# Fused attention and depthwise convolution on 8 cores: from a hand-placed order to a list scheduler over six shared PSUM banks, with a full f32 convolution

## The edit

The kernel is written anew around the same arithmetic for attention. What differs:

- **Order and banks.** `plan()` gives each job its engine, a duration in us, a due time in steps, what it waits for, and which bank it opens or frees. `Work.order` walks through time and, whenever an engine is free, takes the job with the smallest due time of those whose inputs are ready; the engines' programs follow that static order. Six banks are shared by all tiles, with at most `MOST` open of a kind (3 for scores, 3 for maxima, 3 for projections). `pv` is issued one step at a time, the ring of probabilities has 4 steps, maxima run up to 2 steps ahead (`MAX_LEAD`).
- **Sums.** `DEN_GROUPS` is (8,) for every half: 12 runs of `den` for 30, and 168 additions for 132. DVE takes one of a step's two additions at steps 2, 5, 7 of a half (first image) and 5, 7 (second), 28 in all, and all 14 of the last half; POOL takes 126.
- **Inverses.** The inverted sums are written to a small DRAM tensor and read back, repeated, with one DMA: 3 DMAs for 6 for each half. The last half is inverted in 4 pieces.
- **Convolution.** A block is 4 x 8 pixels x 4 points, 4 blocks to a chunk of 4 rows, each one true-f32 matmul (two instructions) against f32 tents, up to 14 x 18 outputs; sums over all blocks of a channel tile have 6400 columns for 7656 x 3. ACT normalises and repeats the pixels four times in one instruction (`repeat`); the plane's weights, loaded in packed form, are put on in the copy out of the bank (`turn_out`, DVE). `weigh`, `norm_weights`, the rounding and the split are gone. Six windows for a channel tile; its image is stored in two parts.
- **Head.** x and the weights come on SP's queue, the small constants as one DMA on ACT's. The first head group is packed in halves (`packed_first`), 48 smaller DMAs issued from SP and ACT, and its maxima go through the first half of the keys before the second. ACT rounds the normalised image straight from x. The tents are made after the first maxima's copy, due at step 6.
- **Tail.** Of the second image's projection the first half of the queries is due beside the last attention half, and for the second half only head group 2's products wait for the last division (`max(g, 1 ...)` in `plan`).

```diff
-DEN_GROUPS = [(4, 2, 2)] * 5 + [(4, 4)] * 3 + [(4, 2, 2)] * 2 + [(4, 4), (8,)]
+DEN_GROUPS = [(8,)] * HALVES
-PROB_RING = 3
+PROB_RING = 4
-RECIP = 8
+RECIP = 4
+BLOCK_Y, BLOCK_X = 4, 8
+Z_RING, REPEAT_RING = 4, 6
+WINDOWS = ((0, 1), (2,), (3,), (4,), (5,), (6, 7))
+DVE_ADDS_FROM = LAST - KT
+DVE_HELPS = ((2, 5, 7), (5, 7))
+def by_pool(u):
+    if u in DEN_FIRST:
+        return 0
+    if u >= DVE_ADDS_FROM:
+        return 0
+    return ADDS - (u % KT in DVE_HELPS[u * BATCHES // LAST])
+COLUMN_US = .00047
+POOL_BANKS = 6
+MOST = {"scores": 3, "smax": 3, "turn": 2, "win": 2, "v": 2, "qk": 2, "proj": 3, "gn": 1, "max_rows": 1}
+WAITING, MAX_LEAD = 1e6, 2.
+class Work:
+    def order(self, arrivals):
...
+                    if best and best[2] <= due or any(ready.get(n, WAITING) > now for n in after):
+                        continue
+                    if opens and (open_tiles.get(opens[0], 0) >= MOST[opens[0]] or min(free.values()) > now):
+                        continue
+                    best = lane[at[e][kind]]
...
+    put("DVE", ("tent",), 4., 6, [("consts_in",), ("max_copy", 0)])
...
+                put("POOL" if pool else "DVE", ("add", u, n), 2.42 if pool else 1.25, u + 1, after)
...
+        put("PE", ("pv", u), HG * tile, u + 1.5, after)
...
+                after = [("attn_rest", b, qc, max(g, 1 if b == 1 and qc == 1 else 2)), ("proj_rest",)]
...
+CONV_FROM, CONV_PACE = 66, 1.7
+STORE_AT = (3, WINDOWS_CT - 1)
...
+            def write_den(x):
+                sp.wait_ge(den_inverted, x + 1)
+                sp.dma_start(den_small, den_flat[:]).then_inc(den_written, 16)
+            def repeat_den(x):
+                sp.wait_ge(den_written, 16 * (x + 1))
+                sp.dma_start(rden[:], den_small.unsqueeze(1).to_broadcast([HG, D, QN])).then_inc(den_back, 16)
...
+            def conv(b, c, k):
...
+                if k == 0:
+                    pe.wait_ge(z_ready, b * CHUNKS + c + 1)
...
+                mm = pe.matmul(rows[:, lo - top:end - top, left:right], z[:, (b * CHUNKS + c) % Z_RING, k],
+                               tent[:, lo - up:end - up, left - side:right - side], start=first,
+                               stop=(k == BLOCKS - 1 and r == WINDOWS[w][-1]), skip_group_check=True)
...
+            def repeat(b, c):
...
+                act.activation(repeats[:, n % REPEAT_RING].rearrange("c p y x k -> c p y k x"), pixels, ACT.Identity,
+                               bias=shift[1][:, 0:1], scale=rstd[1][:, 0:1]).then_inc(repeated, 1)
...
+            def invert(x):
+                dve.wait_ge(den_spread, 16 * (x + 1))
+                dve.reciprocal(den_flat[:], den_flat[:]).then_inc(den_inverted, 1)
...
+            def turn_out(b, c):
...
+                weights = convw_s[:, c // CHUNKS_CT].unsqueeze(1).to_broadcast([P, BLOCKS, P])
+                dve.tensor_tensor(z[:, n % Z_RING], banks[BANK["turn", b, c]][:].rearrange("q (k c) -> q k c", c=P),
+                                  weights, ALU.mult).then_inc(z_ready, 1)
...
+            def add(u, n):
+                if n >= by_pool(u):
+                    add_up(dve, u, n, dve_summed)
```

More of the change, by code:

```diff
@@ L455, in xn_count, with unit, conv_us @@
     return XN_PARTS * b + xn_order(b).index((ct, h)) + 1
-def build(nc, x, out, wqkv, wproj, bproj, gavg, ident, convw, coord, radius, lin_x, band, lin_y, band_y):
+def unit(k):
+    half, rest = divmod(k, MAX_UNITS)
+    keys, rest = divmod(rest, MAX_UNITS // QC)
+    j, tile = divmod(rest, MT)
+    return j, half * MT + tile, keys
+def conv_us(r, k):
+    (lo, end), (left, right) = reach_y(r), reach_x(k)
+    return .03 + (end - lo) * (right - left) * 4 * COLUMN_US
+COLUMN_US = .00047
+PE_OUT, OUT, LAND = .23, .09, 2.2
@@ L543, in build @@
         dev = [sb(f"dev{i}", [P, CT]) for i in range(2)]
-        spread = [sb(f"spread{i}", [P, CT]) for i in range(2)]
+        spread = sb("spread", [P, CT])
         gvar = [sb(f"gvar{i}", [P, 1]) for i in range(2)]
@@ L904, in gn @@
                     pe.wait_ge(stats_ready[i], 2)
[L905 removed]
+                    mm = pe.matmul(ps[:, 0:CT], gavg_s[:], spread[:], start=True, stop=True)
                 else:
@@ L1400, in outputs @@
-                dve.tensor_tensor(part, side[bank][:, (lo - top) * IMG:(end - top) * IMG], part,
-                                  ALU.add).then_inc(out_ready, 1)
-            def add(u):
-                for n in range(HG // ADD_HEADS - dve_adds(u), HG // ADD_HEADS):
+                    dve.wait_ge(out_ready, n - 1)
+                part = ys[b][:, ct, lo * IMG:end * IMG].rearrange("c (y x) -> c y x", x=IMG)
+                rows = banks[BANK["win", b, ct, w]][:, 0:(end - lo) * ROW].rearrange("c (y x) -> c y x", x=ROW)
@@ L1405, in add @@
+                dve.tensor_tensor(part, rows[:, :, 1:1 + IMG], part, ALU.add).then_inc(out_ready, 1)
+            def add(u, n):
+                if n >= by_pool(u):
                     add_up(dve, u, n, dve_summed)
-            parts = {"split_weights": split_weights, "xn_rest": xn_rest,
-                     "tent": make_tent, "stats": stats, "gn": gn, "norm_x": norm_x,
-                     "smax": smax, "max_rows": max_rows, "invert": invert, "qk_lo": qk_lo, "proj_out": proj, "shift": shift_of,
-                     "turn_lo": turn_chunk, "outputs": outputs, "add": add}
+            parts = {"w_rest": split_weights, "xn_rest": xn_rest, "tent": make_tent, "stats": stats, "gn_red": gn,
+                     "norm_x": norm_x, "max": maximum, "max_copy": max_copy, "invert": invert,
+                     "invert_part": invert_part, "qk_lo": qk_lo, "proj_out": proj, "shift": shift_of,
+                     "turn_out": turn_out, "outputs": outputs, "add": add}
```

1141 lines of the change are left out of this document (558 added, 583 removed).

## The program it belongs to

```python
x = x + attention(_gn(x))      # 12 heads of 32, q, k, v from qkv_w (1152 x 384), softmax, proj_w, proj_b
x = x + depthwise(_gn(x))      # 11 x 11 kernel for each of 384 planes
```

## Where the time went without the edit

| what | value |
|---|---|
| median of 3 runs | 614.38 us (614.15 to 614.64) |
| profiled execution, slowest core (5), from first to last instruction | 622.3 us |
| spans of the 8 cores in it | 612.1 to 622.3 us |
| matmul instructions | 3046 |
| mean granted clock of the traced core 5, of the fastest core 1 | 0.931, 0.983 |
| one instruction of 128 x 512 | exponential on ACT 0.60 us, rounding 0.62, split on POOL 1.28, bias and residual on DVE 0.74 |
| busy in the span | TensorE (PE) 92%, DVE 62%, POOL 62%, ACT 53% |

### Profiler output for the unedited kernel

How to read it: one execution, slowest core, us unless ns; L and a number is a source line. 1 busy time by engine, 2 the same in 40 slices (tenths; PEclk the granted TensorE clock), 3 DMA queues, 4 the chain that set the end, 5 groups by cost and what they waited for, 6 DMA issues and landing times.

```text
span 622.3 us, 8806 instructions; the slowest of 8 cores (612.1 to 622.3 us)
## 1 busy us (share of the span) xinstructions
PE 572.7 (92%) x3046; PEld 358.1 (58%) x3046; DVE 383.3 (62%) x634; ACT 330.2 (53%) x638; POOL 384.0 (62%) x302
## 2 busy tenths in 40 slices
PE   0769999999999999999999999899899999988997
PEld 0568646554355544556655455344335777667997
DVE  3948977575564676554466567656564746775443
ACT  1511254466655466554654555546477677515662
POOL 4600094667975759349977769957889655415550
PEclk9978888888888999999999999989898999899999
DMA  8044281031740345206273032450303003030001
GB/s 236 29 102 101 74 193 39 1 14 55 176 33 2 20 101 108 13 2 120 51 111 60 2 19 48 106 68 2 18 1 20 2 36 18 35 102 35 2 35 68
DMA packets 20580, 35.11 MB, mean 56 GB/s; under 512 B 7672, under 2 KB 9272, under 8 KB 20536
## 3 DMA queue, kind: packets, MB, share of 16 engines
q1 hardware_dynamic: 18792, 32.19, 29.0%
q10 hardware_dynamic: 1744, 2.36, 1.2%
HBM read 9.36 MB, written 3.15 MB: 20 GB/s over the span
## 4 chain that ended last, share of the span: by engine, by line
PE 72%; DVE 9%; issue 6%; ACT 5%; SPq 3%; POOL 3%; DMA 2%; ACTq 0%; POOLq 0%; DVEq 0%
PE score_t L862 14%; PE acc_o L877 14%; PE side L839 10%; PE side L942 8%; PE side L827 6%; PE acc_d L891 5%; PE side L811 4%; DVE halfmax L1339 3%; PE side L978 3%; SPq L769 2%; ACT probs L1087 2%; PE side L919 2%; POOL probsum L651 2%; DMA y_first<-in_x 2%; PE acc_d L942 1%
## 5 line engine op out<-in xcount | busy, mean ns | idle before, releaser
L1339 DVE TENSOR_REDUCE halfmax<-side 128x1 f32<-128x512 f32 x384 | 246.3, 683 | 146.6 <-PE side L839 145.8
L1087 ACT ACTIVATE probs<-score_t 128x512 f32<-128x512 f32 x384 | 220.2, 601 | 171.5 <-PE score_t L862 166.0
L862 PE MATMUL score_t<-qp,kp 97*128 97x512 f32 x384 | 175.8, 460 | 8.0 <-ACT probs L1087 7.5
L651 POOL TENSOR_TENSOR probsum<-probs 128x1024 f32<-128x1024 f32 x42 | 99.1, 2376 | 113.3 <-ACT probs L1087 74.6
L839 PE MATMUL side<-kp,qp 96*128 96x512 f32 x384 | 158.3, 424 | 2.3 <-DVE halfmax L1339 1.8
L862 PEld LDWEIGHTS score_t<-qp,kp 97*128 97x128 f32 x384 | 75.5, 198 | 114.7 <-ACT probs L1087 62.3
L651 POOL TENSOR_TENSOR probsum<-probsum,probs 128x1024 f32<-128x1024 f32 x48 | 113.1, 2382 | 1.5 <-ACT probs L1087 1.3
L877 PE MATMUL acc_o<-probs,v 128*32 128x512 f32 x768 | 101.3, 649 | 0.0
L839 PEld LDWEIGHTS side<-kp,qp 96*128 96x128 f32 x384 | 77.6, 202 | 22.1 <-DVE halfmax L1339 11.0
L877 PEld LDWEIGHTS acc_o<-probs,v 128*32 128x32 f32 x768 | 21.0, 114 | 47.9 <-issue 31.1
L942 PE MATMUL side<-tent_hi,stage 128*128 128x264 f32 (+3 forms) x156 | 46.4, 298 | 2.0 <-DVE y_first L1400 1.3
(11 more groups left out here) (169 smaller groups left out, 762.3 us busy)
## 6 DMA issues: line engine op xcount, KB each, us to landing
qp<-stage SPq DMA_DIRECT2D x72, 128.0 KB, 2.4
kp<-zw SPq DMA_DIRECT2D x72, 128.0 KB, 2.4
y_first<-in_x SPq DMA_DIRECT2D x6, 512.0 KB, 6.1
rden<-kp SPq DMA_DIRECT2D x44, 64.0 KB, 6.8
attn<-in_x SPq DMA_DIRECT2D x4, 512.0 KB, 4.3
out_y<-y_first SPq DMA_DIRECT2D x3, 512.0 KB, 2.7
v<-in_x SPq DMA_DIRECT2D x3, 512.0 KB, 6.3
out_y<-v SPq DMA_DIRECT2D x3, 512.0 KB, 2.6
```

What stands on the lines that cost most here:

```text
L651: e.tensor_tensor(total, before, probs[:, u % PROB_RING, heads, :], ALU.add).then_inc(done, 1)
L862: pe.matmul(score_t[k % 2][:], kp[0:3 * D + 1, s, j, t * P:(t + 1) * P], qp[0:3 * D + 1, s, qc, j, :], start=True, stop=True).then_inc(st_ ...
L1087: act.activation(probs[:, u % PROB_RING, j, :], score_t[k % 2][:], ACT.Exp, scale=SCALE).then_inc(exp_done, 1)
L1339: dve.tensor_reduce(halfmax[:, half, col, keys:keys + 1], side[BANK["smax", a, k]][:], AX.X, ALU.max).then_inc(smax_read, 1)
```

## On the chip

Change in run time: -4.4%.

The changed kernel takes 589.93 us (median of 4 runs, 584.06 to 591.61), the kernel before on the same chip 614.45 us (614.15 to 614.64): a ratio of 0.956, 95% interval 0.951 to 0.961. The ratio leaves out the run of 591.61 us, in which one die was granted a clock of 0.93 to 0.96. Faster by 4.4%, where 7.4% was forecast.

What follows compares the result with a forecast made beforehand. PE was taken to bound the middle, with bubbles. Head 62, middle 444 (402 + 28 + 14) and tail 70.5 gave 576.5 us of span, times 0.987 a forecast of 569 us; range 542 to 604.

Steps and rivals of the forecast that it cites:

- the head: Start to first exponential: qk_lo starts near 24 us, first maximum near 31, first exponential at 62, 13 us earlier.
- the bubbles: Middle: PE gaps of 56 us fall by half to 28, with three score banks and single-step pv.
- the lock: Middle: 28 DVE additions wait for POOL's running one, 2.38 us at worst; 34 us on DVE, 14 reaching PE.
- the convolution: Middle and tail: f32 blocks at 1.81 ns a column, so a chunk takes 1.82 us against 1.96.
- the saving by `den`: Middle: den falls to 11 runs, 10.2 us of PE; 18 saved runs are the largest single term, 16.8 us.
- the step from span to time: Whole kernel: the traced core's span times 0.987 gives the median time, 576.5 us becoming 569.
- middle: PE's need over the clock: Middle: PE needs 374 us at full clock, 402 at a granted clock of 0.93, 10 less than before.
- tail: Last exponential to end: 79.8 us falls to 70.5, 7.1 from an earlier second-image convolution and 2.2 from its chunks.
- the rival in which it stays: Whole middle: clock stays at 0.81, giving 636.5 us of span, a time of 628; chance 0.03.
- The third rival: Middle, slower: DVE additions wait 2.38 us each, 67 us, two thirds reaching PE, gaps stay; time 627; chance 0.07.
- The inverse through DRAM: Each half: one DMA less in the chain of waits, hidden; if late, some 2 us for each of 11 halves.
- The marks: Trace signs: wrong if first exponential after 70 us, POOL or DVE waits over 60, conv blocks over 0.55, middle over 480.

Runs made afterwards that it cites:

- the edit above: Kernel with sums over four and POOL making all additions, with the second image's two x loads issued behind the first head group's packs: 576.5 us.
- the fastest: Changed kernel with sums over four tiles (two runs of den a half) and no DVE help until the last half: 573.8 us, ratio 0.922.

## Review

### Why the prediction was right and where it was not

The sign held, and most mechanisms in kind (the head, the bubbles, the lock, the convolution) but not the saving by `den`; 589.9 us lies in the range, 21 us above the forecast. Half of the 21 lie in the span (587.1 for 576.5), half in the step from span to time. That the number came so near is in part luck: with the clock that the trace shows and its step from span to time, the prediction's own terms give 62 + 374 / 0.97 + 42 + 70.5 + 2.8 = 563 us, 27 under the measured.

| term | forecast | measured |
|---|---|---|
| head | 62 | 70.9 |
| middle: PE's need over the clock | 374 / 0.93 = 402 | 367 / 0.97 = 378 |
| middle: gaps and lock | 28 + 14 | 65 |
| tail | 70.5 | 73.1 |
| from span to time | x 0.987 = -7.5 | +2.8 |

- **Head, 9 us off: the mis-sized term that costs the span most.** The start of `qk_lo` was put at 24 us and the first maximum at 31; they came at 26.8 and 37.3. `qk_lo` waited for ACT, which rounds two more pieces of weights first (2.8 us), and the last DMA of the first pack took 5.49 us to land in the traffic of two loads of x, not the 2.4 of the earlier trace rows; without the loads (the edit above) a like one took 2.0 to 2.4.

```profile
25.13 1.15 ACT L971 CAST wproj_hi<-probs 128x1152 fp32r<-128x1152 f32 x1
```

```profile
26.80 0.69 DVE L1301 TENSOR_TENSOR stage_q<-bank,stage_q 128x512 fp32r<-128x512 f32 x1 [1.16 <-ACT stage_q L1039]
```

  The 32 maxima took 26 us as planned. Then the order puts v's matmuls in the row's way, +3.3 us. The step counted DVE's maxima and the DMAs up to the first exponential, and not PE's queue.
- **Clock.** 0.93 was the mean of a core that had been at 0.81 for 160 us. After never shows that level in its trace, and the rival in which it stays isn't what its four runs show (mean clocks 0.93 to 0.98). Of the 24 us that the term is under the forecast the clock makes 17; they hid the next error, +23.
- **PE's need.** The other 7: 45 of the second image's `proj` matmuls were to move into the middle, 27 did (81 for 99), and of `qk` it has 141 for 156.
- **Gaps.** 28 us were left for bubbles; without DVE's help 47 to 51 are left, for 70 in the old order at a like clock. So the order does remove about a third of them, but not half, and not by its third score bank. Which of its other properties does it wasn't separated.
- **The lock.** 34 us on DVE and 14 on PE were forecast for the 28 early additions. The sum was nearly right: the 28 take 75 us, 41 more than alone (35 on core 0), and 65 - 51 = 14 us of gaps go with the help, its plain work included. Its bound was wrong: "2.38 us at worst" took the wait to end with POOL's running instruction, and it can last through four of them, 7 and 8 us; the two longest make over a third of the 41 us, and one of them alone some 8 us of the kernel's time.
- **`den`.** Named "the largest single term", 16.8 us. The runs are gone, 12 are left, and the saving is not to be had: it needs either 14 additions a half on POOL, which becomes the bound, or DVE's help, which meets the lock. The third rival's mechanism, additions in place of `den`, is what happened in kind (41 us of waits for its 67); only the rest of the change outweighed it, so its side of no change was wrong. All told the long sums cost this kernel 13 to 16 us.
- **Tail.** The way to the last division took 7.9 us for 8.4, that to the last statistics 9.0 for 8.1, and from the shift to the second image's convolution it took 5.0 us, not 2.6: `repeat` takes 1.3 us, not the 0.7 taken for it, and three chunks' transposes (12) stand ahead of the first matmul.

```profile
521.88 1.28 POOL L1133 TENSOR_TENSOR attn<-attn,rden 128x512 f32<-128x512 f32 x1 [15.36 <-DVE rden L1296]
...
534.70 0.30 ACT L1008 ACTIVATE shift<-gmean,rstd 128x1 f32<-128x1 f32 x1 [1.63 <-POOL rstd L1119]
535.03 6.67 ACT L1024 ACTIVATE repeats<-y_second,shift,rstd 128x512 f32<-128x512 f32 x6
```

```profile
530.90 0.69 DVE L1207 BATCH_NORM_STATS2 bst<-y_second 128x6 f32<-128x512 f32 x1
```

```profile
536.47 3.26 PE bank L913 x12
539.73 1.50 PE bank L928 x6
```

- **Convolution: right.** A middle channel tile takes 14.74 us, 1.84 a chunk, for the 14.5 and 1.82 forecast; the price of f32 columns taken from `pv` held for blocks of 126 to 252 columns:

```profile
552.43 1.58 PE L928 MATMUL bank<-tent,stage_q 128*128 128x182 f32 x8
...
567.17 1.58 PE L928 MATMUL bank<-tent,stage_q 128*128 128x182 f32 x8
```

By the Trainium skill ("FP8 and Floating Point Precision", "TensorE Precision Notes") a true f32 product takes four passes; the rows agree.

- **What cost nothing, as forecast.** The inverse through DRAM: `invert` is 0.24 us on DVE, and POOL's divisions wait for it 25.9 us in all, in a middle in which POOL is idle for 96; PE doesn't wait for them. ACT's load in the middle is 273 us for 275.
- **The marks.** Twelve runs of `den`, the channel tile and the long early additions came as said; the first exponential on core 5, after 70 us, is one of the marks named for a wrong step, and the tail missed its 68 to 73 by 0.1. In the chain DVE has 8% and POOL 6% of the span, 47 and 35 us: each under the 60 that were named.
- **From span to time.** The traced span of before was 1.3% over the median time, through that core's clock; the factor 0.987 carried this over to a kernel that hasn't it. That is 10 us of the 21.

### What to carry to other kernels

An engine that is busy for 62% of the time is no free resource if what you add to it shares something with its neighbour: count additions on VectorE and GpSimd as one resource, and let only one of the two add in a stretch (all of it on VectorE, ahead of PE's maxima, was worse still). PE's work saved is worth what it costs the engine that takes over; in the old kernel 16.8 us saved on PE put 81 us more on POOL, and the time rose. And scale a traced span only after a look at all cores' clocks: take the duration from one whose clock the other kernel will have.

### What the runs showed of the hardware

- A VectorE addition of two SBUF operands that starts while POOL works can be passed over by several POOL instructions in a row: 8.17 and 9.38 us for one that alone takes 1.21 in the mean and at most 1.23 (122 of them in two kernels). It ends 1.1 us after a POOL instruction ends: at a pause of POOL every time, where POOL's next follows at once in 39 of 80 cases. The Trainium skill ("SBUF — State Buffer", "Who interferes with whom") states that a VectorE instruction with two SBUF inputs contends with a GpSimd one that reads SBUF, and that the port pair which they share is an exclusive lock; the trace agrees, and shows besides that the wait need not end with the first.
- A reduction from PSUM is free of it: 682 ns in after, 680 with POOL almost idle. By the same section of the Trainium skill an instruction with at most one SBUF input, outside the 2-port modes, doesn't contend with GpSimd; the trace agrees.
- ACT writes 512 columns of `repeats`, in the layout of L1024, in 1.31 to 1.33 us, and 512 columns of `probs` in 0.60.
- A clock of 0.81 is in the trace of the kernel before, on six cores, for 160 to 161 us; no other trace here shows it, though PE is as busy: 0.99 is the clock in the middle of the fastest. It can last longer: in one execution of the kernel with two score banks, not traced, cores 0 to 3 were granted 0.81 to 0.82 in the mean and took 625 to 630 us, cores 4 to 7 were granted 0.97 and took 580 to 588; one of before has the same, 653 to 656 for 607 to 613 us. What the Trainium skill ("TensorE: Matmul & The Clock Gate", "Seeing it yourself") says of a die with three busy cores, 13/16 while the load lasts, would by the sum above have made the middle 367 / 0.81 + 65 = 518 us, 75 longer (an estimate); in the traces no core shows it, and in the two executions one die does and the other, under the same load, doesn't.
